# One DRAM tensor for batch 0's inputs, and GpSimd as the builder of most of the token-mixing weights

## The diff under test

The host puts what batch 0 reads into one tensor, `lead`, in contiguous blocks in the order of their transfers: the first half of depth 0 of x; `weighted_sum` with the first depth's `weight` beside it; the second half of depth 0 of x; the weights of the other three depths; depths 1 to 3 of x. There are seven transfers where there were ten, in another order, and rows of 1 KB are gone. VectorE builds depth 0's first half of `wtok` twice, once rounded straight into `wtok_hi` and once in fp32; GpSimd builds all the rest (the second half of depth 0, then depths 1, 2, 3). ScalarE splits the first half of depth 1 of x before that depth's weights. `ws_sb` moves into a part of `u`, a buffer `m_sb` of its own takes over its later use, and there are nine warm-up matmuls.

```diff
--- before.py
+++ after.py
@@ -65,12 +65,16 @@
 CONV1_BANKS = (6, 7)
 CONV2_BANKS = (2, 3)
 FFN_BANKS = (4, 5)
+LEAD_X, LEAD_W = 0, T
+LEAD_X_SECOND = LEAD_W + CH * C + C
+LEAD_W_REST = LEAD_X_SECOND + T
+LEAD_X_REST = LEAD_W_REST + (D - 1) * C
 LAST_PAIR = (B - 1, PAIRS - 1)
 LAST_FFN_BANKS = (6, 6, 7, 2)
-WARM_UP = 10
-
-
-def build(nc, x, ws, w, vec, chan, qkv_w, proj_w, conv1_w, conv2_w, dft, freq, out):
+WARM_UP = 9
+
+
+def build(nc, lead, x, vec, chan, qkv_w, proj_w, conv1_w, conv2_w, dft, freq, out):
     with ExitStack() as ctx:
         def sb(name, shape, dt=F32):
             return ctx.enter_context(nc.sbuf_tensor(name, shape, dt))
@@ -102,7 +106,8 @@
         uv_parts = v[:, 0].rearrange("p t c n -> p (t c n)")[:, 0:2 * CH * C].rearrange(
             "p (a m c n) -> p a m c n", a=2, m=CH, c=CH)
         late_v = v[:, 1].rearrange("p t c n -> p (t c n)")
-        w_bc = late_v[:, 0:D * C].rearrange("p (d o) -> p d o", d=D)
+        w_rest = late_v[:, 0:(D - 1) * C]
+        w_bc = w_rest.rearrange("p (d o) -> p d o", d=D - 1)
         uv = late_v[:, 0:2 * CH * C].rearrange("p (a c n) -> p a c n", a=2, c=CH)
 
         h = sb("h", [P, B, TT, C])
@@ -111,8 +116,11 @@
         xn2 = (xn[:, :, :], x_ring[:, 3, :].rearrange("p (t n) -> p t n", t=TT))
         xn_hi = sb("xn_hi", [P, B, CH, T], F32R)
         xn_lo = sb("xn_lo", [P, B, CH, T], F32R)
-        ws_sb = sb("ws_sb", [P, T])
-        m_full = ws_sb[:].rearrange("p (m n) -> p m n", m=CH)
+        lead_w = u[:, B - 1, :, :].rearrange("p t n -> p (t n)")[:, 0:CH * C + C]
+        ws_sb = lead_w[:, 0:CH * C]
+        w_first = lead_w[:, CH * C:CH * C + C]
+        m_sb = sb("m_sb", [P, T])
+        m_full = m_sb[:].rearrange("p (m n) -> p m n", m=CH)
         qk = sb("qk", [P, TT, C])
         qkv_hi = sb("qkv_hi", [P, CH, 3 * C], F32R)
         qkv_lo = sb("qkv_lo", [P, CH, 3 * C], F32R)
...
@@ -226,20 +235,21 @@
             def load_x(b, d):
                 if b == 1:
                     sp.wait_ge(first_xlo_ready, CH * (d + 1))
-                elif b >= 2:
+                else:
                     sp.wait_ge(xlo_ready, D * (b - 2) + d + 1)
-                sp.dma_start(x_ring[:, d, :], x[b, d]).then_inc(x_in[d], 16)
-
-            sp.dma_start(ws_sb[:, 0:C], ws[:, 0:C]).then_inc(ws_in, 16)
-            sp.dma_start(w_bc[:, 0, :], w[:, 0:C]).then_inc(w_in, 16)
-            sp.dma_start(x_ring[:, 0, 0:T], x[0, 0, :, 0:T]).then_inc(first_x_in, 16)
-            sp.dma_start(ws_sb[:, C:CH * C], ws[:, C:CH * C]).then_inc(ws_rest_in, 16)
-            sp.dma_start(x_ring[:, 0, T:CH * T], x[0, 0, :, T:CH * T]).then_inc(x_in[0], 16)
-            sp.dma_start(w_bc[:, 1, :], w[:, C:2 * C]).then_inc(w_second_in, 16)
-            load_x(0, 1)
-            sp.dma_start(w_bc[:, 2:D, :].rearrange("p d o -> p (d o)"), w[:, 2 * C:D * C]).then_inc(w_rest_in, 16)
-            for d in range(2, D):
-                load_x(0, d)
+                sp.dma_start(x_ring[:, d, :], x[b - 1, d]).then_inc(x_in[d], 16)
+
+            def load_lead(dst, start):
+
+                n = dst.shape[-1]
+                return sp.dma_start(dst, lead[0:1, start * P:(start + n) * P].rearrange("a (p n) -> (a p) n", p=P))
+
+            load_lead(x_ring[:, 0, 0:T], LEAD_X).then_inc(first_x_in, 16)
+            load_lead(lead_w, LEAD_W).then_inc(lead_w_in, 16)
+            load_lead(x_ring[:, 0, T:CH * T], LEAD_X_SECOND).then_inc(x_in[0], 16)
+            load_lead(w_rest, LEAD_W_REST).then_inc(w_rest_in, 16)
+            for d in range(1, D):
+                load_lead(x_ring[:, d, :], LEAD_X_REST + (d - 1) * CH * T).then_inc(x_in[d], 16)
             sp.dma_start(vecs[:], vec).then_inc(vec_in, 16)
             for b in (1, 2):
                 for d in range(D):
@@ -287,7 +297,7 @@
                     rows = [slice(i * T + t * P, i * T + (t + 1) * P) for t in range(TT)]
                     wc = slice(i * C, (i + 1) * C)
                     if d == 0:
-                        pe.wait_ge(first_whi_ready, i + 1)
+                        pe.wait_ge(first_whi_ready if i == 0 else second_whi_ready, 1)
                     else:
                         pe.wait_ge(wtok_hi_ready, d)
                     pe.wait_ge(first_xhi_ready, unit)
@@ -640,16 +650,13 @@
             def copy(dst, src, done):
                 nc.scalar.activation(dst, src, ACT.Copy).then_inc(done, 1)
 
-            def first_wtok_split(i):
-
-                act.wait_ge(first_w_built, i + 1)
-                copy(wtok_hi[:, 0, i * C:(i + 1) * C], wtok[:, 0, i * C:(i + 1) * C], first_whi_ready)
+            def first_wtok_split():
+
+                act.wait_ge(second_w_built, 1)
+                copy(wtok_hi[:, 0, C:CH * C], wtok[:, 0, C:CH * C], second_whi_ready)
 
             def wtok_split(d):
-                if d == 1:
-                    act.wait_ge(second_wtok_ready, 1)
-                else:
-                    act.wait_ge(late_wtok_ready, d - 1)
+                act.wait_ge(wtok_ready, d)
                 copy(wtok_hi[:, d, :], wtok[:, d, :], wtok_hi_ready)
 
             def first_x_split(d, i):
@@ -810,11 +817,13 @@
                 act.wait_ge(m_ready, 2)
                 copy(m_hi[:], m_full, mhi_ready)
 
-            first_wtok_split(0)
             first_x_split(0, 0)
-            first_wtok_split(1)
+            first_wtok_split()
             first_x_split(0, 1)
-            for d in range(1, D):
+            first_x_split(1, 0)
+            wtok_split(1)
+            first_x_split(1, 1)
+            for d in range(2, D):
                 wtok_split(d)
                 first_x_split(d, 0)
                 first_x_split(d, 1)
@@ -966,19 +975,24 @@
                 pool.wait_ge(st3_ready, b + 1)
                 nc.gpsimd.tensor_tensor(r3[:, b], st3[:], minus_half[:, 0:TT], ALU.pow).then_inc(r3_ready, 1)
 
+            def second_wtok_build():
+
+                pool.wait_ge(lead_w_in, 16)
+                nc.gpsimd.tensor_tensor(wtok[:, 0, C:CH * C], ws_sb[:, C:CH * C], w_first,
+                                        ALU.mult).then_inc(second_w_built, 1)
+
             def wtok_build(d):
 
-                if d == PAIR:
-                    pool.wait_ge(ws_in, 16)
-                    pool.wait_ge(ws_rest_in, 16)
+                if d == 1:
                     pool.wait_ge(w_rest_in, 16)
                 nc.gpsimd.tensor_tensor(wtok[:, d, :].rearrange("p (c o) -> p c o", c=CH),
-                                        ws_sb[:].rearrange("p (c o) -> p c o", c=CH),
-                                        w_bc[:, d:d + 1, :].to_broadcast([P, CH, C]), ALU.mult).then_inc(late_wtok_ready, 1)
+                                        ws_sb.rearrange("p (c o) -> p c o", c=CH),
+                                        w_bc[:, d - 1:d, :].to_broadcast([P, CH, C]), ALU.mult).then_inc(wtok_ready, 1)
 
             constants()
-            wtok_build(2)
-            wtok_build(3)
+            second_wtok_build()
+            for d in range(1, D):
+                wtok_build(d)
             gains()
             for b in range(B - 1):
                 r1_pow(b)
@@ -1000,23 +1014,21 @@
 
         @block.vector
         def _(dve):
-            def first_wtok_build(i):
-
-                dve.wait_ge(ws_in if i == 0 else ws_rest_in, 16)
+            def first_wtok_hi():
+
+                dve.wait_ge(lead_w_in, 16)
+                nc.vector.tensor_tensor(wtok_hi[:, 0, 0:C], ws_sb[:, 0:C], w_first, ALU.mult).then_inc(first_whi_ready, 1)
+
+            def first_wtok_build():
+
+                nc.vector.tensor_tensor(wtok[:, 0, 0:C], ws_sb[:, 0:C], w_first, ALU.mult).then_inc(first_w_built, 1)
+
+            def first_wtok_lo_split(i):
                 if i == 0:
-                    dve.wait_ge(w_in, 16)
-                nc.vector.tensor_tensor(wtok[:, 0, i * C:(i + 1) * C], ws_sb[:, i * C:(i + 1) * C], w_bc[:, 0, :],
-                                        ALU.mult).then_inc(first_w_built, 1)
-
-            def second_wtok_build():
-
-                dve.wait_ge(w_second_in, 16)
-                nc.vector.tensor_tensor(wtok[:, 1, :].rearrange("p (c o) -> p c o", c=CH),
-                                        ws_sb[:].rearrange("p (c o) -> p c o", c=CH),
-                                        w_bc[:, 1:2, :].to_broadcast([P, CH, C]), ALU.mult).then_inc(second_wtok_ready, 1)
-
-            def first_wtok_lo_split(i):
-                dve.wait_ge(first_whi_ready, i + 1)
+                    dve.wait_ge(first_whi_ready, 1)
+                    dve.wait_ge(first_w_built, 1)
+                else:
+                    dve.wait_ge(second_whi_ready, 1)
                 cols = slice(i * C, (i + 1) * C)
                 nc.vector.tensor_tensor(wtok_lo[:, 0, cols], wtok[:, 0, cols], wtok_hi[:, 0, cols].bitcast(F32),
                                         ALU.subtract).then_inc(first_wlo_ready, 1)
@@ -1272,17 +1284,13 @@
                     nc.vector.scalar_tensor_tensor(
```

(32 more changed lines are left out.)

## The computation

```python
# x (4, 512, 256, 4), weighted_sum (256, 256), weight (256, 4)
h = einsum('bhid,oi,od->bho', x, weighted_sum, weight)
h = h + attn(layernorm(h))   # rmsnorm, qkv, exp features, kv, proj, GELU MLP
h = h + real(ifft(fft(layernorm(h)) @ w_freq)) + bias
```

## Where the time went without the edit

| what | value |
|---|---|
| time, median of 3 runs | 191.82 us (191.6 to 191.85) |
| profiled execution: its own time | 192.79 us |
| its span | 191.1 us |
| TensorE (PE) busy | 184.7 us, 97% |
| VectorE (DVE) busy | 142.3 us, 74% |
| ScalarE (ACT) busy | 115.1 us, 60% |
| GpSimd (POOL) busy | 31.1 us, 16% |
| chain that ended last | PE 90%, DMA 3%, DVE 2%, SPq 2%, POOL 1%, ACT 1% |
| TensorE's granted clock | full in all 40 slices |

### Its profile

The page is one execution under the profiler, slowest core; times in us unless marked ns, Lnnn a source line. Parts: engine busy times, 40 slices in busy tenths (PEclk is TensorE's granted clock), DMA queues, the critical chain, the costliest instruction groups (busy, mean ns, idle before and its releaser), DMA issues.

```text
span 191.1 us, 3493 instructions
## 1 busy us (share of the span) xinstructions
PE 184.7 (97%) x1348; PEld 174.5 (91%) x1348; DVE 142.3 (74%) x279; ACT 115.1 (60%) x225; POOL 31.1 (16%) x34
## 2 busy tenths in 40 slices
PE   7879999999999999999999999999999999999994
PEld 7779999999999898898998999888998999999993
DVE  0699938689664637683991796999874995898885
ACT  3467677887514698383177577999796633622220
POOL 3070140501700300000002000200230200020671
PEclk9999999999999999999999999999999999999999
DMA  5976899864000000000000000000000001101106
GB/s 148 292 294 232 270 345 368 308 232 160 0 0 3 0 0 0 3 0 0 0 3 0 0 0 5 2 0 0 3 0 0 3 0 55 55 3 50 60 5 220
DMA packets 5632, 14.91 MB, mean 78 GB/s; under 512 B 752, under 2 KB 1520, under 8 KB 5616
## 3 DMA queue, kind: packets, MB, share of 16 engines
q1 hardware_dynamic: 5616, 14.69, 21.8%
HBM read 12.59 MB, written 2.10 MB: 77 GB/s over the span
## 4 chain that ended last, share of the span: by engine, by line
PE 90%; DMA 3%; DVE 2%; SPq 2%; POOL 1%; ACT 1%; issue 0%; POOLq 0%
PE ps L275 20%; PE ps L277 20%; PE ps L276 20%; PE ps L328 7%; PE ps L407 4%; PE ps L411 4%; PE ps L409 4%; PE ps L433 4%; DMA v<-w 3%; PE ps L371 2%; PE ps L472 2%; PE ps L302 1%; PE ps L306 1%; PE ps L383 1%; POOL wtok L975 1%; DVE wtok_lo L1026 1%
## 5 line engine op out<-in xcount | busy, mean ns | idle before, releaser
L641 ACT ACTIVATE xhi_ring<-x_ring 128x512 fp32r<-128x512 f32 (+1 forms) x36 | 27.3, 771 | 5.2 <-DMA x_ring<-x 3.9
L275 PE MATMUL ps<-wtok_hi,xhi_ring 128*128 128x256 f32 x96 | 27.6, 287 | 0.0
L276 PE MATMUL ps<-wtok_hi,xlo_ring 128*128 128x256 f32 x96 | 27.2, 283 | 0.0
L277 PE MATMUL ps<-wtok_lo,xhi_ring 128*128 128x256 f32 x96 | 27.2, 283 | 0.0
L641 ACT ACTIVATE xn_hi<-ps 128x512 fp32r<-128x512 f32 x24 | 13.1, 594 | 13.7 <-PE ps L328 13.7
L781 ACT ACTIVATE x_ring<-ps,vecs 128x512 f32<-128x512 f32 x16 | 10.9, 684 | 14.5 <-PE ps L277 14.4
L276 PEld LDWEIGHTS ps<-wtok_hi,xlo_ring 128*128 128x128 f32 x96 | 18.4, 192 | 0.0
L277 PEld LDWEIGHTS ps<-wtok_lo,xhi_ring 128*128 128x128 f32 x96 | 18.4, 192 | 0.0
L275 PEld LDWEIGHTS ps<-wtok_hi,xhi_ring 128*128 128x128 f32 x96 | 18.4, 192 | 0.0
L275 PE MATMUL ps<-c_hi,xhi_ring 128*128 128x256 f32 x64 | 18.0, 282 | 0.0
L277 PE MATMUL ps<-c_lo,xhi_ring 128*128 128x256 f32 x64 | 17.8, 279 | 0.0
(11 more groups left out here) (143 smaller groups left out, 542.3 us busy)
## 6 DMA issues: line engine op xcount, KB each, us to landing
x_ring<-x SPq DMA_DIRECT2D x15, 512.0 KB, 5.5
out<-h SPq DMA_DIRECT2D x7, 256.0 KB, 2.0
wtok<-conv_w SPq DMA_DIRECT2D x2, 512.0 KB, 3.9
wtok<-qkv_w SPq DMA_DIRECT2D x1, 768.0 KB, 6.7
x_ring<-x SPq DMA_DIRECT2D x2, 256.0 KB, 3.9
k<-freq SPq DMA_DIRECT2D x1, 512.0 KB, 7.7
x_ring<-chan SPq DMA_DIRECT2D x1, 512.0 KB, 3.2
ws_sb<-ws SPq DMA_DIRECT2D x2, 128.0 KB, 2.8
```

The costliest lines, as they stand in the source:

```text
L275: nc.tensor.matmul(bank_ap, w_hi, m_hi_, start=first, stop=False)
L276: nc.tensor.matmul(bank_ap, w_lo, m_hi_, start=False, stop=False)
L277: return nc.tensor.matmul(bank_ap, w_hi, m_lo_, start=False, stop=last)
L641: nc.scalar.activation(dst, src, ACT.Copy).then_inc(done, 1)
```

## On the chip

Change in run time: +0.53%.

The changed kernel is slower: 193.41 us against 192.62 us, medians of 22 runs each, ratio 1.0053 with a 95% interval of 1.0032 to 1.0074. The 191.82 us known before the prediction stood at the low end of the old kernel's 22 runs (191.6 to 195.95 us), so the ratio is the number to go by. It compares means, which lie 1.0 us apart. Every ratio here leaves out executions more than 1.5% above the fastest of their kernel, in this comparison the one at 195.95 us. Of the 22 executions of the changed kernel, 17 show a mean granted clock of 0.998 or more and take 193.33 us in the median; the other five show 0.991 and take 194.38 to 194.74 us. The profiled execution, with its own time of 194.66 us beside a span of 192.9 us, is one of these five.

The account below looks back on a forecast made before the run. TensorE, busy 97% of the span, was taken as the bound, with batch 0's change passed on. Between ends of 18.8 us by data and 20.3 us held, nearer the latter, about 0.3 us saved gave 191.5 us, range 190.4 to 192.6.

Parts of the forecast that it names:

- the counterweight: VectorE in batch 0: its subtractions don't finish while GpSimd builds; three builds of 1.73 us run from 6.8 to 12.0 us.
- batch 0 alone decides: Before batch 1 at 20.40 us: whatever batch 0 gains or loses reaches the end unchanged; nothing behind it is touched.
- the transfers bring depth 1 earlier: Batch 0's loads: weights for depths 1 to 3 near 6.8 us, depth 1 of x near 8.8 us.
- The end by data alone: Batch 0 without holds: depth 1 starts near 9.9 us, batch 0 ends near 18.8 us, 1.6 us early.
- a residue ends only after GpSimd's build: VectorE, depths 0 and 1: builds run over the residues, so that of depth 1's first half comes near 12.6 us.
- the truth lies between the held case and the one by data alone: Whole kernel: a result between both ends of batch 0, nearer the held case, about 0.3 us saved, 191.5 us.
- the held case: Batch 0 with residues held by GpSimd's builds: it ends near 20.3 us, only 0.1 us early.
- TensorE's clock stays up: TensorE in batch 0: never stated; groups of four matmuls were counted at 0.48 us throughout.
- The way to the other side: Batch 0: weights at 7.7 us, one VectorE operation per build, end near 21.3 us, kernel 192.7 us; slower had chance 0.27.

## Afterwards

### Why the prediction was wrong

It forecast 0.3 us saved and gave 0.27 to slower; the kernel became 0.53% slower, about 1.0 us (in absolute time 193.41 us, outside the 190.4 to 192.6 forecast; 0.8 us of that miss is the starting point, as the kernel before measured 192.62 us beside it and not 191.82). The main cause is the one that the prediction named as the counterweight: GpSimd's builds of the token-mixing weights hold up VectorE's residues (subtractions with two inputs in SBUF), and three and a half builds stand where two stood, and earlier. With one wait added to the changed kernel, so that GpSimd builds depth 3 only after VectorE has the residues of depth 1 and of depth 2's weights, the kernel took 192.09 us, ratio 0.9958 to the kernel before, where the change itself has 1.0053. Nothing but the moment of that build was altered.

- **That batch 0 alone decides, and what it loses is passed on unchanged: right.** Batch 1 began 1.82 us later in the profiled execution, and its span is 1.8 us longer. With the wait added it began 0.7 us earlier and the span was 0.7 us shorter. Only with the transfers alone changed did part of a gain get lost behind batch 0: 0.3 of 0.7 us reached the end.
- **That the transfers bring depth 1 earlier: right in direction, too large.** The weights of depths 1 to 3 were put at 6.8 us and x of depth 1 at 8.8; in the profiled execution they landed at 8.04 and 9.24 us. Depth 1 was to start near 9.9 us and started at 10.44. The end by data alone, 18.8 us, doesn't follow from the forecast's own terms either: six units of 1.44 us behind 9.9 us give 18.5. With the transfers alone changed and the old division of work the kernel took 192.65 us, ratio 0.9988 (0.9969 to 1.0006), so they aren't what made it slower.
- **That a residue ends only after GpSimd's build: right for the one that mattered, and its time near by luck.** The residue of depth 1's first half was put at 12.6 us and came at 12.83: 0.68 us of work took 1.78, ending 0.54 us after the build that ended at 12.29. The terms behind this number were off in opposite directions: three builds at 1.73 us from 6.8 us on, where two took about 1.3 us each and the third 1.75, from 8.04 on. A build takes 1.3 us alone; the 1.73 us read before already contained a wait for VectorE. Nor is every residue held: the one of depth 1's weights, begun at 10.42 us, 0.12 us before the third build, took 0.71 us, and it was the build that ran long. The residues of depth 0 had ended at 8.01 us, before the first of the three builds began.
- **That the truth lies between the held case and the one by data alone: this step failed.** The forecast mixed 18.8 and 20.3 us as if the hold applied in part. It applied in full at the group that mattered: ahead of the third group of depth 1's first half, TensorE waited 0.96 or 0.97 us for a held residue in the profiled executions of the changed kernel, of each half of the change alone, and with ten warm-ups. With fillers in TensorE's gaps it waited 0.95 us, half a depth earlier. The held case was no middle value either: in the profiled execution it comes to 20.6 us once the slow clock is taken off (22.22 less 1.64). For the executions at full clock it is an estimate, as none was traced: batch 1 begins 170.7 us before the end in the traces of both kernels, so with a median span of 191.6 us they began it near 20.9 us. The forecast had 20.3.
- **That TensorE's clock stays up: this was assumed without a word, and is the missing term.** TensorE stood still for 1.15 us, worked 1.48 us and stood still for 0.97 us, and then four groups took 3.56 us at a granted clock of 0.50 (1.2 GHz) instead of 1.92. Five of 22 executions of the changed kernel have it. That is, the profiled one shows it, and the other four have its mean clock, 0.991. The five take 194.57 us in the median, the others 193.33; spread over all that is 5/22 of 1.24 us, about 0.3 us, and the other 0.7 us are lost at full clock (193.33 less 192.62). The page before, with a clock of 1.00 throughout, gave no row for it; of 42 executions of the kernel before whose clock is known, none lies under 0.997.
- **The way to the other side, weights landing only at 7.7 us and one VectorE operation per build, with batch 0 ending near 21.3 us and 192.7 us in all: right in direction, and given too small a chance.** The weights landed at 8.04 us, and the third build lay over depth 1's residues. But only one residue was held, and without the slow clock batch 0 would have ended at 20.6 us. The loss of 0.9 us that this way gave is near the measured 1.0 us by luck, as 0.3 us of the latter is the clock. The range ended at 192.6 us, below this way's own time.

Two rivals fell. If the merged tensor and its transfers were at fault, the new division of work with the old ten transfers would be as fast as the kernel before; it took 195.6 us (ratio 1.0105, 1.0054 to 1.0156). If the missing tenth warm-up matmul let the clock fall, putting it back would keep the clock up; it still fell in three of twelve executions. That the port is the place where the two engines meet is the reading of the Trainium skill, "SBUF — State Buffer", section "Who interferes with whom". The traces agree: a subtraction took 0.68 us beside an idle GpSimd and up to 1.78 us beside a build, and a build 1.3 or 1.75 us according to which of the two had started. No run tried a VectorE operation with a single input in its place.

What stays open is where the whole 0.7 us at full clock goes, as the trace with the slow clock taken off loses only 0.18 us in batch 0, and why the executions at full clock scatter from 192.88 to 194.27 us. The landing of the weights, 6.87 to 8.04 us in the traces with these transfers, is a candidate that wasn't isolated. In the trace where it was earliest, three residues took 1.54, 1.77 and 1.78 us, but most of its late end, about 1.0 us, is that of eight matmuls put in to keep TensorE busy. Those fillers didn't keep the clock up in every execution either: one of ten showed 0.989. So what share of the loss is the clock's rests on comparing executions with and without its fall. Nor is it known where the kernel with the transfers alone lost 0.4 of the 0.7 us that it had gained in batch 0.

### What to carry to other kernels

Work moved to GpSimd isn't off the path when VectorE's two-input operations on the path run at the same time: count each GpSimd operation as a stretch in which such an operation that starts behind it doesn't finish, and place it where the consumer has slack. One wait that kept a build back until the critical residues were done turned 0.5% slower into 0.4% faster. Before trusting a duration of either engine, look whether the other was busy beside it, and where idle time is added to a matmul stretch, look at the granted clock behind it and at how many executions show it fall.

### What was unexpected of the hardware

- The granted clock fell to 0.50 after two idle times of 1.15 and 0.97 us with 1.48 us of work between, and came back about 3 us later. Only five of 22 executions of the same kernel show its mean clock of 0.991; in the ten where the second idle time had gone, none was under 0.998. Idle times of 1.33 us in the kernel before and 0.97 us with the transfers alone left it at 1.00 in their traces.
- The profile's clock near the start is not to be taken at its word: with the old transfers and the new division of work, groups of four matmuls started 0.85 us apart between 6.8 and 10.2 us, as slow as later at 0.50, but the granted clock reads 1.00 there.
- The two engines took turns: of three builds back to back (1.28, 1.31 and 1.75 us) only the last had a VectorE operation started ahead of it, and the VectorE operation after that waited for it in turn.
- The same transfer of 384 KB landed anywhere from 6.87 to 8.04 us in five traces, which decides over which residues GpSimd's builds lie.
